# Moving the second layer's embedding product and reordering the weight stream in a two-layer conditioned attention kernel

### Which function is being tuned?

```python
def _L0_cond_ref(x, emb, src_mask, ...):          # layer 0: linear attention
    xn = _layernorm(x, norm_scale, norm_bias)
    q, k, v = xn @ Wq + bq, xn @ Wk + bk, xn @ Wv + bv
    q = jax.nn.softmax(q, axis=-1); k = jax.nn.softmax(k, axis=2)     # by heads, k masked
    attn = jnp.einsum('bhse,bhsd->bhed', k, v)
    y = jnp.einsum('bhtd,bhed->bhte', q, attn)
    emb_out = jax.nn.silu(emb) @ film_emb_W + film_emb_b              # the embedding product
    scale, shift = jnp.split(emb_out, 2, axis=-1)
    h = _layernorm(y, film_norm_scale, film_norm_bias) * (1.0 + scale[:, None, :]) + shift[:, None, :]
    return x + jax.nn.silu(h) @ film_out_W + film_out_b

def _L1_cond_ref(x, emb, src_mask, ...):          # layer 1: softmax attention
    q, k, v = ...                                  # as above, from layer_norm(x)
    att = jax.nn.softmax(jnp.einsum('bnhl,bmhl->bnmh', q, k) + mask, axis=2)
    y = jnp.einsum('bnmh,bmhl->bnhl', att, v).reshape(Bx, Tx, Dx)
    e = jax.nn.silu(emb) @ emb_w + emb_b           # the embedding product of layer 1
    scale, shift = jnp.split(e[:, None, :], 2, axis=2)
    h = layer_norm(y, sb_norm_w, sb_norm_b) * (1.0 + scale) + shift
    return x + jax.nn.silu(h) @ out_w + out_b
```

### Which lines change?

The eight pieces of layer 1's embedding weight move forward in the stream, around the K weights of layer 1, and its four products move on TensorE from unit 2 (behind `k1(0, 0)`) into unit 1 of layer 0. Its copy goes to a tile of its own and moves forward on ScalarE, its turning and reading move with it. The spreading transfers are issued behind all loads. The casts of K's weights, the root of unit 2 and the upper and lower parts of Q's second half change place in their engines' lists.

```diff
...
           + [("w", 0, OW, h) for h in range(2)]
-          + [("w", 1, m, h) for m in (KW, QW, VW) for h in range(2)]
-          + [("e", 1, k) for k in range(EC)]
-          + [("w", 1, OW, h) for h in range(2)])
+          + [("e", 1, k) for k in range(4)]
+          + [("w", 1, KW, h) for h in range(2)]
+          + [("e", 1, k) for k in range(4, EC)]
+          + [("w", 1, m, h) for m in (QW, VW, OW) for h in range(2)])
 PLACE = {piece: i for i, piece in enumerate(PIECES)}
...
         x_cols = xt[:].rearrange("p (c s t) -> p c s t", c=C, s=2)
-        emb_rows = xt[:, 0:D]
+        emb_rows = [xt[:, 0:D], z_tanh[:].rearrange("p s c t -> p (s c t)")[:, 0:D]]
         z = yz[:].rearrange("p s (c t) -> p s c t", c=C)
...
                          wide_dram.rearrange("(a n) d -> a (n d)", a=1).broadcast_to([P, 4 * D])).then_inc(wide_in, 16)
-            all_embedding = PLACE["e", 1, EC - 1] + 1
-            for i in range(RING, all_embedding - RING):
+            for i in range(RING, len(PIECES)):
                 load(i)
             spread_k(0)
-            for i in range(all_embedding - RING, all_embedding):
-                load(i)
             spread_q(0)
-            for i in range(all_embedding, len(PIECES)):
-                load(i)
             spread_k(1)
...
             k_scale(1, 1)
+            root(2)
             lower(1, QW, 0)
-            root(2)
             lower(1, QW, 1)
...
                 if u > 1:
-                    act.wait_ge(emb_turned, u - 1)
+                    act.wait_ge(emb_turned, 1)
                 for s in range(2):
...
                 act.wait_ge(emb_used, EC // 2 * (n + 1))
-                act.wait_ge(xlo_done, 4 + 2 * n)
-                nc.scalar.copy(emb_rows, bank_t[:, 0]).then_inc(emb_copied, 1)
+                if n == 0:
+                    act.wait_ge(xlo_done, 4)
+                else:
+                    act.wait_ge(out_done, 2)
+                nc.scalar.copy(emb_rows[n], bank_t[:, 0]).then_inc(emb_copied, 1)
 
...
                 need(act, out_done, 2 * (u - 1) + s + 1)
+                if u == 1:
+                    act.wait_ge(emb_turned, 2)
                 at = chunks_of(u, part)
...
 
-            upper(1, KW, 0)
-            upper(1, KW, 1)
             y_norm(0, 0)
...
             tanh(0, 1)
+            upper(1, KW, 0)
             u_upper(0, 1)
+            upper(1, KW, 1)
             q_expose(1, 0)
...
             q_read(1)
+            copy_embedding(1)
             x_scale(2)
...
             tanh(1, 1)
-            q_upper(0, 1)
             u_upper(1, 0)
             u_upper(1, 1)
-            copy_embedding(1)
+            q_upper(0, 1)
             x_norm(3)
...
                 if (u, s) == (2, 1):
-                    pe.wait_ge(emb_read, 4)
+                    pe.wait_ge(y_read, 4)
                 by_rows(v_bank(u, s), VW, s, x_hi, x_lo).then_inc(v_done, 1)
...
                     pe.wait_ge(qT_done, p + 1)
-                if p == 0 and s == 1:
-                    pe.wait_ge(emb_read, 2)
+                if s == 1:
+                    pe.wait_ge(emb_read, 2 * p + 2)
                 bank = (bank_y, bank_t)[s]
...
                 if n == 1 and k == 0:
-                    pe.wait_ge(y_read, 4)
+                    pe.wait_ge(y_read, 2)
                 for j in range(2):
...
                 for c in range(C):
-                    last = nc.tensor.transpose(bank_t[:, 1, c * P:(c + 1) * P], emb_rows[:, c * P:(c + 1) * P], ident[:])
+                    last = nc.tensor.transpose(bank_t[:, 1, c * P:(c + 1) * P], emb_rows[n][:, c * P:(c + 1) * P], ident[:])
                 last.then_inc(emb_turned, 1)
...
             turn_y(0, 1)
+            embed(1, 0)
+            embed(1, 2)
             v_rows(1, 0)
             out_rows(0, 0)
+            embed(1, 4)
             out_rows(0, 1)
...
             turn_q(1)
+            embed(1, 6)
             turn_x(2)
...
             v_times_k(1, 1)
+            turn_embedding(1)
 
...
             turn_y(1, 1)
-            embed(1, 0)
-            embed(1, 2)
             q1(0, 1)
             v_rows(2, 0)
-            embed(1, 4)
             out_rows(1, 0)
             out_rows(1, 1)
-            embed(1, 6)
-            for n in range(C):
-                rough(0, n)
-            turn_embedding(1)
-            for n in range(C, 2 * C):
+            for n in range(2 * C):
                 rough(0, n)
...
             attn_blocks(1, 1)
+            read_embedding(1)
 
...
             u_form(1, 0)
-            q_lower(0, 1)
             u_form(1, 1)
...
             u_lower(1, 1)
+            q_lower(0, 1)
             v_read_out(2, 0)
...
             x_stats(3)
-            for n in range(C):
-                maxima(0, n)
-            read_embedding(1)
-            for n in range(C, 2 * C):
+            for n in range(2 * C):
                 maxima(0, n)
...
```

### What does the profiler show before the change?

The page is one execution under the profiler, slowest core; times in us unless marked ns, Lnnn a source line. Parts: engine busy times, 40 slices in busy tenths (PEclk is TensorE's granted clock), DMA queues, the critical chain, the costliest instruction groups (busy, mean ns, idle before and its releaser), DMA issues.

```text
span 190.1 us, 3614 instructions; the slowest of 8 cores (187.9 to 190.1 us)
## 1 busy us (share of the span) xinstructions
PE 175.7 (92%) x1128; PEld 145.0 (76%) x1128; DVE 116.7 (61%) x270; ACT 85.3 (45%) x130; POOL 66.6 (35%) x96
## 2 busy tenths in 40 slices
PE   5968999899999996799995999999999999999993
PEld 6958956559977885799583667788999787788981
DVE  5579899266678982677744297703328993224771
ACT  4789655083874634923441014666134300443340
POOL 7300299800779098193502020227360200201100
PEclk9996999999999999999999999999999999999998
DMA  4899946759473403324699980000004471100002
GB/s 123 244 307 287 353 140 162 270 143 257 168 211 79 156 0 110 110 76 148 128 255 236 163 194 26 3 0 0 3 0 110 81 145 55 55 0 0 3 0 112
DMA packets 12476, 23.36 MB, mean 123 GB/s; under 512 B 1189, under 2 KB 7333, under 8 KB 12330
## 3 DMA queue, kind: packets, MB, share of 16 engines
q1 hardware_dynamic: 12168, 23.09, 44.8%
q10 hardware_dynamic: 290, 0.05, 0.2%
HBM read 18.94 MB, written 1.05 MB: 105 GB/s over the span
## 4 chain that ended last, share of the span: by engine, by line
PE 62%; DMA 19%; DVE 5%; ACT 4%; issue 4%; POOL 3%; SPq 1%; DVEq 0%; ACTq 0%; POOLq 0%
DMA raw<-stream 19%; PE bank_a L784 8%; PE bank_y L898 4%; PE bank_y L1012 4%; PE bank_t L1012 4%; PE bank_a L987 3%; PE bank_b L987 3%; PE bank_b L784 3%; PE bank_b L898 3%; PE bank_t L919 3%; POOL w_lo L420 2%; PE bank_y L884 2%; PE bank_y L903 2%; PE bank_a L762 2%; PE bank_b L762 2%
## 5 line engine op out<-in xcount | busy, mean ns | idle before, releaser
L420 POOL TENSOR_TENSOR w_lo<-raw,w_hi 128x512 fp32r<-128x512 f32 x24 | 31.2, 1327 | 37.5 <-ACT w_hi L500 37.5
L500 ACT CAST w_hi<-raw 128x1024 fp32r<-128x1024 f32 x16 | 16.3, 1045 | 8.1 <-DMA raw<-stream 6.0
L784 PE MATMUL bank_a<-xT_hi,w_hi 128*128 128x256 f32 x64 | 16.7, 297 | 2.6 <-ACT xT_hi L529 2.6
L784 PE MATMUL bank_a<-xT_hi,w_lo 128*128 128x256 f32 x64 | 16.6, 298 | 0.1
L426 POOL TENSOR_TENSOR v<-v,cols_sb 128x512 f32<-128x512 f32 x4 | 4.5, 1116 | 33.0 <-DVE v L1211 33.0
L784 PEld LDWEIGHTS bank_a<-xT_hi,w_hi 128*128 128x128 f32 x64 | 12.5, 199 | 2.9 <-issue 2.9
L739 PE MATMUL bank_a<-ident 128*128 128x128 f32 x80 | 12.5, 330 | 1.9 <-POOL ident L436 1.9
L739 PEld LDWEIGHTS bank_a<-ident 128*128 128x128 f32 x80 | 12.1, 243 | 1.9 <-issue 1.9
L784 PEld LDWEIGHTS bank_a<-xT_hi,w_lo 128*128 128x128 f32 x64 | 12.8, 205 | 0.4 <-issue 0.4
L609 ACT ACTIVATE prob<-bank_a,score_off 128x512 f32<-128x512 f32 x8 | 5.5, 688 | 15.9 <-PE bank_a L991 15.7
L1290 DVE TENSOR_SCALAR yz<-bank_y,film 128x128 f32<-128x128 f32 x28 | 9.6, 405 | 3.5 <-PE bank_y L884 3.3
(11 more groups left out here) (197 smaller groups left out, 469.9 us busy)
## 6 DMA issues: line engine op xcount, KB each, us to landing
raw<-stream SPq DMA_DIRECT2D x32, 512.0 KB, 6.3
q_wide<-qT SPq DMA_DIRECT2D x8, 256.0 KB, 6.8
wide_rows<-wide SPq DMA_DIRECT2D x1, 1024.0 KB, 13.7
k_wide<-kT SPq DMA_DIRECT2D x8, 128.0 KB, 2.9
out<-res SPq DMA_DIRECT2D x4, 256.0 KB, 2.0
res<-x SPq DMA_DIRECT2D x2, 256.0 KB, 3.6
res<-x SPq DMA_DIRECT2D x1, 512.0 KB, 12.1
cols_sb<-cols ACTq DMA_DIRECT2D x1, 46.0 KB, 7.0
```

Source lines behind the costliest of these rows:

```text
L420: nc.gpsimd.tensor_tensor(out=w_lo[:, m, 2 * h + j], in0=raw[:, slot_of(i), j * D:(j + 1) * D], in1=w_hi[:, m, 2 * h + j].bitcast(F32), op ...
L500: nc.scalar.copy(w_hi[:, m, 2 * h:2 * h + 2].rearrange("p c d -> p (c d)"), raw[:, slot_of(i)]).then_inc(w_upper, 1)
L784: return nc.tensor.matmul(out, w[:, m, c, f * P:(f + 1) * P], x[:, c].rearrange("p s t -> p (s t)"), start=start, stop=stop)
```

### How fast was the old version?

| | before |
|---|---|
| time, median of 3 runs | 192.77 us (192.43 to 193.84) |
| the profiled execution: time | 191.66 us |
| the profiled execution: span of its slowest core | 190.1 us (cores 187.9 to 190.1) |
| TensorE busy | 175.7 us, 92% |
| VectorE, ScalarE, GpSimd busy | 116.7, 85.3, 66.6 us |
| chain that ended last | PE 62%, DMA 19%, DVE 5%, ACT 4% |

### What was predicted before the run?

Bounds: TensorE's own work and the chain through unit 2's normalisation into layer 1's first product. Against 8.4 us lost stood 5.1 saved: 3.3 us slower, 196.0 us, between 192.0 and 199.0; chance 0.66 of slower by over 1%.

### Faster or slower?

The edit cost 2.1% of the run time.

The changed kernel takes 197.96 us (median of 5 runs) against 192.77 us before; the ratio is 1.0214, with a 95% interval of 1.0157 to 1.027, so the change makes the kernel slower.

A forecast was written before the change was run, and what follows sets the result against it.

The forecast's parts named there:

- A slot for K is free only behind the first new product, near 61.7 us, and K lands at 68.0: Ahead of unit 2: the first new embedding pair frees K's ring slot near 61.7 us; the weights land 6.3 us later.
- ScalarE's cast, GpSimd's 5.48 us of differences, then the Q loads, Q landing at 80.8, and the normalisation behind the casts at 81.8 us: Chain into unit 2: K cast 1.0 us, differences until 74.5, Q behind the last embedding pieces, one last cast of 1.0.
- Layer 1's first product moves by 7.9 us and 0.5 for the copy: 8.4 us: TensorE's wait at 79.34 us: normalisation of unit 2 begins 7.9 us later, plus 0.5 for the embedding's copy.
- the Q chain: Q weights load behind the last embedding pieces, ScalarE casts them, then unit 2's normalisation begins at 81.8 instead of 73.90 us.
- The copy in ScalarE's chain costs 0.5 us: On ScalarE, ahead of layer 1's first product: the embedding's copy, now in the chain, adds 0.5 us.
- Behind layer 1's first product 5.1 us are saved: TensorE behind 79.34 us: three embedding pairs leave, 1.93 and 1.06 us, and the 2.10 us load wait between them.
- The fourth pair and the turning save nothing, since the maxima set the pace there: TensorE behind layer 1's first product: removing these two counts as nothing, as VectorE's maxima set the pace around them.
- Spreading behind all loads does not matter: Transfers issued behind all loads should cost nothing, as the loads are through before K's upper parts exist.
- the gate that was named: ScalarE's cast of the late-loading Q weights ahead of unit 2's normalisation, forecast to delay it by 7.9 us.

### Why the prediction came out as it did

The main cause: the change lets loads wait for work that now stands ahead of layer 1's start. In a ring of four slots, layer 1's K pieces, the second half of its embedding pieces and its Q pieces can each be loaded only when an embedding product or a lower part has freed a slot, in a stretch where they used to be there long before. That starts the normalisation of unit 2, with which layer 1 begins, at 84.89 us instead of 73.90 on the slowest core, 11.0 us later, and 5.0 us come back behind it. Two gates hold it, and they are nearly level: the output rows of layer 0's second sequence, which now stand behind an embedding pair that waits for its pieces, and ScalarE's casts of Q, whose pieces load late. With the third embedding pair put behind the output rows alone the kernel took 197.83 us (ratio to before 1.033); with the Q casts moved behind unit 2's upper part alone, and GpSimd's list put right for it, 197.27 us (1.032); with both, 193.03 us (1.010). Over all cores the stretch from the first new product to the normalisation had a median of 21.3 us after the change, 20.4 and 20.5 with one gate away, 16.0 with both; before the change the same stretch took 13.2. The change itself stands at 1.0214 in its own comparison, so by these ratios a little under half of its loss (0.0098 of the time before) stays with both gates away.

Forecast were 196.0 us, within 192.0 to 199.0, and slower; measured were 197.96 us, a ratio of 1.0214. Point by point:

- *A slot for K is free only behind the first new product, near 61.7 us, and K lands at 68.0.* It held on the slowest core, where that product began at 61.61 us and K's first cast at 67.84, its second at 70.90. On four cores the first cast began at 64.9 to 65.6 us.
- *ScalarE's cast, GpSimd's 5.48 us of differences, then the Q loads, Q landing at 80.8, and the normalisation behind the casts at 81.8 us.* The chain held, but as one of two gates: the differences took 5.56 us and the Q casts began at 80.82. On cores 0 and 3 nothing but these casts held the normalisation, at 83.85 and 83.56 us, about 2 us later than forecast: on core 0 the first cast began at 81.65 us, 0.85 later than the forecast landing, and a second cast, which the sum did not count, ran behind it from 82.89 us.
- *Layer 1's first product moves by 7.9 us and 0.5 for the copy: 8.4 us.* This step failed. It counted the new pairs ahead of the output rows as work of 2.9 us that the Q chain would hide. The third of them had a load to wait for, by the same rule of slots that the prediction applied to K: its pieces could be issued only behind the second pair. It waited 4.16 us, the granted clock was 0.54 in the 6.6 us behind the wait, and the output rows ended at 80.2 us instead of 69.2. On six of the eight cores, the two slowest among them, these rows and not Q came last, by 0.3 to 1.8 us, and on the slowest layer 1's first product began at 90.98 us instead of 79.34: 11.6 us later, not 8.4. With TensorE kept busy through the wait the same stretch, third pair and output rows, took 4.0 us instead of 6.8, so the clock alone is 2.8 us of that delay on this core; no time was won by it, as the idle products that kept it busy took 5.52 us themselves.
- *The copy in ScalarE's chain costs 0.5 us.* It did: the scaling behind it began 0.48 us after the copy (88.35 to 88.83).
- *Behind layer 1's first product 5.1 us are saved.* On the slowest cores it was 5.6 us (110.8 us from that product to the end before, 105.1 after). But 2.10 us of the 5.1 was a wait that only the slowest core of before had at that length, the others 0.92 us or less; core 0 won 3.8 us.
- *The fourth pair and the turning save nothing, since the maxima set the pace there.* That held: without these 1.5 us of work (by the starts of the rows, 1.0 for the pair and 0.5 for the turning) TensorE waits 1.50 us for the maxima at the same place.
- *Spreading behind all loads does not matter.* The K transfers were issued at 100.5 us and landed 2.8 us later in the median, the first rough scores ran near 115 us, and no wait for a transfer stands in that stretch.

By the terms of the sum, then, forecast were +8.4 and -5.1, and the slowest cores showed +11.6 and -5.6, 6.0 us of span; the medians differ by 5.2 us. The range held because it was wide enough, and because the gate that was named lies within 2 us of the one that was missed: that much of it was luck.

On the slowest core the granted clock was 1.00 from 61 to 69 us, while the engine worked without a gap, 0.54 in the 6.6 us behind 4.16 us of idle time, and 1.00 again from 80 to 86 us; with idle products in the gap it was 1.00 throughout. The Trainium skill (TensorE: Matmul & The Clock Gate, "What's actually happening") says that the throttled state is TensorE's default and that activity releases it. The trace agrees.

Open is the last 1%: with both gates away the kernel still took 1.0098 times as long as before. The rows point at the root of unit 2, which GpSimd then forms behind K's lower parts and K's scaling, at 78.01 us on the slowest core instead of 71.98 before the change; that this is the cause is argued from the rows and not shown, as no run took it away.

### What carries over to other kernels?

In a ring of slots, moving a consumer forward moves the loads of everything behind it in the stream, whoever uses them: write down for each piece which instruction frees its slot, and add landing time from there, for every mover and not only for the first one found. When two gates are nearly level, taking either away alone shows next to nothing (1.033 and 1.032 here, 1.010 for both), so test the pair before calling either innocent. And an edit meant to isolate a gate may reorder another engine's list: with Q's casts moved, 115.1 us followed the start of unit 2 instead of 111.2, and 112.0 once GpSimd's roots were put ahead of the late work.

### What did the runs show of the hardware that was not expected?

The loads do not land alike on the cores. In all seven profiles with the new order of the stream, one core of each neighbouring pair (0 and 1, 2 and 3, 4 and 5, 6 and 7) began K's first cast 1.3 to 4.6 us later than the other, and not always the same one. Part of this can come from ahead of the loads; counted on each core from the start of the first new pair, which frees K's slots, the cast began 4.4 to 5.0 us later on the earlier core of a pair and 5.5 to 7.3 us later on the other. After the change these casts began, from core 0 to core 7, at 67.92, 65.03, 64.89, 68.51, 67.81, 65.64, 65.34 and 67.84 us, and the four later cores are those with spans of 194.8 to 196.1 us, the others having 191.4 to 192.2; in the kernel with both gates away the later ones were 0, 2, 4 and 6. Before the change, with the loads ahead of their use, unit 2's normalisation started within 1 us on all cores (73.19 to 74.15), after it within 4.7 (80.22 to 84.89). The time is that of the slowest core, so a wait for a load costs what the later core of a pair pays.

The Trainium skill (HBM Reference, "Specifications (TRN2)") says that the two cores of a pair share one domain's bandwidth. That would fit the pairs, but no run here took one core of a pair away, so it stays a suggestion.
